# Dealing the ring's items to a unit's steps by engine time instead of by score columns

**Profiler page.** One profiled execution on the slowest core, in us unless ns is written; L12 is line 12 of the kernel. 1 busy time (PEld: TensorE's weight loads), 2 busy tenths in 40 slices (PEclk: granted clock), 3 DMA queues, 4 the chain that ended last, 5 costly groups with the idle time before them and its releaser, 6 DMA issues.

```text
span 1332.5 us, 26463 instructions
## 1 busy us (share of the span) xinstructions
PE 1277.4 (96%) x7524; PEld 615.1 (46%) x7524; DVE 1105.0 (83%) x2677; ACT 810.4 (61%) x1761; POOL 306.4 (23%) x440
## 2 busy tenths in 40 slices
PE   6799999999998999999999999999999999999998
PEld 4577777777775332333333233333333333333237
DVE  7989998989887999698898788889879888888603
ACT  2454454444443766766776676676766667667782
POOL 4634344444441110210101111021010111111112
PEclk9999999999999999999999999999999999999999
DMA  7022221211111430160080052025008006100003
GB/s 224 12 53 48 61 60 37 60 27 34 36 37 25 56 45 2 19 81 3 2 99 2 3 68 33 2 35 66 2 3 99 2 2 81 21 2 2 1 1 126
DMA packets 74488, 52.40 MB, mean 39 GB/s; under 512 B 54398, under 2 KB 68502, under 8 KB 74350
## 3 DMA queue, kind: packets, MB, share of 16 engines
q1 hardware_dynamic: 74350, 50.69, 22.5%
HBM read 33.51 MB, written 16.78 MB: 38 GB/s over the span
## 4 chain that ended last, share of the span: by engine, by line
PE 82%; DVE 10%; issue 3%; ACT 2%; POOL 1%; DMA 0%; DVEq 0%; SPq 0%; ACTq 0%; POOLq 0%
PE bank L879 20%; PE bank L828 19%; PE bank L857 14%; PE bank L705 10%; PE bank L737 6%; PE bank L698 4%; DVE chunk_max L1276 2%; PE bank L955 2%; PE bank L690 2%; DVE bank L1281 2%; PE bank L731 1%; ACT arena L1102 1%; PE bank L845 1%; PE bank L760 1%; PE bank L836 1%
## 5 line engine op out<-in xcount | busy, mean ns | idle before, releaser
L1276 DVE TENSOR_REDUCE chunk_max<-bank 128x1 f32<-128x512 f32 x768 | 504.9, 685 | 74.3 <-PE bank L828 70.8
L828 PE MATMUL bank<-arena 99*128 99x512 bf16 (+3 forms) x1212 | 419.1, 353 | 16.4 <-DVE chunk_max L1276 4.8
L857 PE MATMUL bank<-arena 102*128 102x512 bf16 (+3 forms) x1280 | 397.2, 349 | 6.3 <-ACT arena L1102 3.9
L1102 ACT ACTIVATE arena<-bank 128x512 f32<-128x512 f32 (+1 forms) x640 | 317.5, 585 | 127.7 <-PE bank L857 126.7
L828 PEld LDWEIGHTS bank<-arena 99*128 99x128 bf16 x1212 | 114.5, 97 | 380.7 <-DVE chunk_max L1276 174.0
L1281 DVE CUSTOM_DVE_ANT_0 bank<-bank,mask_row 128x128 f32<-128x128 f32 (+3 forms) x512 | 249.4, 496 | 33.7 <-PE bank L828 31.3
L1102 ACT ACTIVATE w_rest<-bank 128x512 f32<-128x512 f32 (+1 forms) x320 | 128.8, 474 | 79.3 <-PE bank L857 77.1
L1102 ACT ACTIVATE w_gate_up<-bank 128x512 f32<-128x512 f32 (+1 forms) x320 | 141.8, 543 | 51.2 <-PE bank L857 50.8
L857 PEld LDWEIGHTS bank<-arena 102*128 102x128 bf16 x1280 | 123.0, 98 | 105.3 <-ACT arena L1102 19.5
L879 PE MATMUL bank<-arena 128*32 128x512 f32 (+1 forms) x1280 | 164.0, 584 | 0.2
L705 PE MATMUL bank<-w_gate_up,arena 128*128 128x512 f32 (+1 forms) x512 | 161.9, 460 | 0.0
(11 more groups left out here) (127 smaller groups left out, 1381.2 us busy)
## 6 DMA issues: line engine op xcount, KB each, us to landing
arena<-qk_scratch SPq DMA_DIRECT2D x84, 256.0 KB
qk_scratch<-arena SPq DMA_DIRECT2D x96, 128.0 KB, 2.2
out_dram<-x_all SPq DMA_DIRECT2D x8, 512.0 KB, 2.9
arena<-qk_scratch SPq DMA_DIRECT2D x48, 64.0 KB, 3.0
x_all<-in_L_attn_x_dram SPq DMA_DIRECT2D x1, 2304.0 KB, 14.2
x_all<-in_L_attn_x_dram SPq DMA_DIRECT2D x1, 1536.0 KB, 10.6
arena<-neg_rows SPq DMA_DIRECT2D x96, 4.0 KB
arena<-alibi_dram SPq DMA_DIRECT2D x8, 96.0 KB
```

Of the source, the lines that this page charges most:

```text
L828: nc.tensor.matmul(ring_ps[slot][:, 0:keys], q_t[i][0:ROWS_MAX, h, t * P:(t + 1) * P], k_t[i][0:ROWS_MAX, h, c * GROUP:c * GROUP + keys], ...
L857: last = nc.tensor.matmul(score_ps[h][:, off:GROUP], k_t[i][0:ROWS_EXP, h, kb * P:(kb + 1) * P], q_t[i][0:ROWS_EXP, h, g * GROUP + off:(g ...
L1102: nc.scalar.activation(probs[step % PROB_BUFFERS][:, h, off:GROUP], score_ps[h][:, off:GROUP], ACT.Exp).then_inc(exped, 1)
L1276: V.tensor_reduce(dst, scores[:, 0:keys], AX.X, ALU.max).then_inc(taken, 1)
```

**Old kernel.**

| what | before |
|---|---|
| median of 3 runs | 1334.93 us |
| profiled execution | 1334.24 us, span 1332.5 us |
| PE busy | 1277.4 us (96%) |
| DVE busy | 1105.0 us (83%) |
| ACT busy | 810.4 us (61%) |
| POOL busy | 306.4 us (23%) |
| granted TensorE clock, mean | 0.996 |

**Computes.**

```python
q, k, v = (_lora(xn, W, A, Bm).reshape(B, T, H, DH).transpose(0, 2, 1, 3) for W, A, Bm in ...)
s = jnp.einsum('bhqd,bhkd->bhqk', q, k) / math.sqrt(DH)
s = s + slopes[:, None, None] * (i - j) + mask          # causal
p = jax.nn.softmax(s, axis=-1)
o = jnp.einsum('bhqk,bhkd->bhqd', p, v).transpose(0, 2, 1, 3).reshape(B, T, E)
attn = o @ Wp.T
# ffn: quantise xn and the weights to FP4 blocks of 16, silu(gate) * up, quantise, down
return x + attn + ffn
```

**Change tried.** The plan's cost of an item and the length of a step were columns of scores plus 64. Now an item has a cost in VectorE's nanoseconds and a fill in TensorE's; a step's length is the next step's scores, the step before's values and 240 ns, and the items' fill counts as time passed. Step 0 takes items too. The rule that sets an item behind a head's scores rounds otherwise.

```diff
-AHEAD_COST = 1.05
+def vector_ns(kind, q):
+    if kind == "neg":
+        return 420
+    t, _, c, keys = CHUNKS[q]
+    return 70 + keys / 0.96 + (5 if c == t // TPG else 0)
+
+def tensor_ns(kind, q):
+    return 400 if kind == "neg" else 6 + CHUNKS[q][3] / 2.4

-    cost = [(AHEAD_COST if ahead else 1.0) * (64 + (200 if kind == "neg" else CHUNKS[q][3])) for kind, ahead, q in items]
-    span = [GROUP - P * max(0, kb - TPG * g) + 64 for g, kb in STEPS]
-    steps = range(1, NSTEP)
-
-    heads_cost = 500
-    whole, work = sum(span[i] for i in steps), (sum(cost) + GROUPS * heads_cost) * (2.0 if last else 1.1 if first else 1.0)
+    cost = [vector_ns(kind, q) * (1.05 if ahead else 1.0) for kind, ahead, q in items]
+    fill = [tensor_ns(kind, q) for kind, _, q in items]
+    width = [GROUP - P * max(0, kb - TPG * g) for g, kb in STEPS]
+    span = [width[(i + 1) % NSTEP] * HPU / 2.4 + width[i - 1] * 4 / 2.4 + 240 for i in range(NSTEP)]
+    steps = range(0, NSTEP)
+
+    heads_cost, heads_fill = 700, 600
+    whole = sum(span[i] for i in steps) + sum(fill) + GROUPS * heads_fill
+    work = (sum(cost) + GROUPS * heads_cost) * (2.0 if last else 1.1 if first else 1.0)
...
         if i in turns:
             out[i].append(turns[i])
             done += heads_cost
+            seen += heads_fill
         while q < len(items) and (done * whole < seen * work or i == NSTEP - 1):
             out[i].append(items[q])
             done += cost[q]
+            seen += fill[q]
             q += 1
...
-                    after = [len(at) * (h + 1) // (HPU + 1) for h in range(HPU)] + [len(at)]
+                    after = [(len(at) * (h + 1) + 2) // (HPU + 1) for h in range(HPU)] + [len(at)]
```

**Predicted.** In the ring phase TensorE and VectorE hold each other up, neither the limit everywhere. Moving about six reductions nets 1.4 to 3 us a unit; seven units at 1.9 us give 13 us: 1321 us, range 1308 to 1334.

**Effect.** The edit saved 0.97% of the run time.

The changed kernel takes 1322.53 us (1318.03 to 1324.54, 4 runs) against 1334.31 us (1333.68 to 1336.94, 4 runs) before. The ratio is 0.9903, with a 95% interval of 0.9874 to 0.9932. Its profiled execution is the fastest of the four, 1318.03 us with a span of 1316.3 us. The mean granted clock over the span is 0.993 in it, and 0.982 in the slowest of the four.

The account below looks back on a forecast made before the run.

Parts of the forecast that it names:

- Seven units at 1.9 us: Whole kernel: each of seven units gains net 1.4 us, up to 3 us where pauses were real; together 13 us.
- Six reductions moved, each worth 0.59 us in a wide step and at most 0.35 us in a narrow one: Per unit, about six of 160 reductions leave wide steps, saving VectorE 3.5 us and costing TensorE at most 2.1 us.
- A step with a narrow own tile is charged for it although TensorE does the neighbours' work there: Diagonal steps: old plan gives them too few items, though TensorE does next scores and previous values there; no separate size.
- Where a unit ends and the next begins it [VectorE's busy time] falls to 15.01 and 13.89 of 20 us: Unit boundaries: VectorE's busy time falls there, against 92% in mostly wide steps; a sign of uneven dealing.
- The end is unchanged: Behind the last unit's items, where ScalarE's exponentials may be the limit: claimed no change; no size given.
- Slower, as the extra items in narrow steps starve ScalarE: Narrow steps: extra items delay scores, ScalarE starves and pays 1 us a unit, giving 1342 us; chance of slower 0.08.

**Why the time and its range were right, and which steps were not.**

**The main cause.** The gain comes from where the items stand: the score chunks that TensorE computes and VectorE reduces beside a unit's 40 steps. TensorE and VectorE take turns to hold each other up, through a ring of three banks, and the more even dealing took time out of both waits. In one middle unit VectorE's idle time fell from 15.1 to 11.8 us, and the waits of TensorE's weight loads for VectorE's reductions from 40.3 to 33.5 us, with the same work. The steps that got more items grew little, and those that gave items up shrank more. In one middle unit seven steps with 14 more items grew by 1.15 us, 0.08 us an item; ten steps with 12 fewer shrank by 3.06 us, 0.26 us an item; steps with unchanged numbers gave 1.59 us more. The unit fell from 109.13 to 105.03 us between ScalarE's copies of its last values, and from 108.81 to 105.49 us between two runs of value matmuls that unit 0 has no influence on. Two runs show that the places are the cause. The new dealing with the old rounding within a step has the whole of it, 104.79 us a unit and 1318.44 us in all. The old rule, changed only so that the last diagonal step of each group takes 3 or 4 items instead of 1 or 2, gives half of it, 107.00 us a unit and 1325.50 us in all.

**The forecast of 1321 us in 1308 to 1334: right.** 1322.53 us was measured, 0.9903 of before. The forecast gain of 13 us was 11.8. That it came so close is luck: the gain of a middle unit was forecast too small, and losses in the last unit and at the loop's jumps were not in the sum.

**"Seven units at 1.9 us": too small.** The six middle units gained 17.6 us together in the profiled executions, 2.9 each with the loop's jumps, and 3.3 to 4.1 us, by the mark, in a unit which has none. These are the two profiled executions, and the one after the change is its kernel's fastest, 4.5 us below the median. Where the other executions lose that, their traces would have to show. Another execution of the same plan for units 0 to 6, with only the last unit dealt otherwise, has nearly the same six middle units (640.77 against 640.95 us) but begins them 3.5 us later, so times differ by that much before unit 1 alone.

**"Six reductions moved, each worth 0.59 us in a wide step and at most 0.35 us in a narrow one": both prices too high, and the number too low.** Fourteen items entered seven steps and cost 0.08 us each, and leaving a step saved 0.26 us. The one was forecast from TensorE's duration and the other from VectorE's, as if each engine alone set the step. Before the change both engines had waits in the unit, 15.1 us for VectorE and 40.3 us for TensorE's weight loads, into which a part of an item can fall; which part does was not measured. These averages don't separate an item's price from the backlog that a step takes over: one step with one item more even shrank, by 0.56 us, behind a step with two fewer. What I left out are the steps whose numbers don't change: they gave 1.59 us, probably by a smaller backlog at their start.

**"A step with a narrow own tile is charged for it although TensorE does the neighbours' work there": true, and its size depends on what else is changed.** With each step's length taken from its own width and the rest of the change kept, the unit took 106.10 us, so that this is worth 1.07 us on top of the others (0.7 us by the value matmuls). Filling the last diagonal steps alone, on the old plan, is worth 1.5 to 2.1 us. Step 0 is worth 1.0 to 1.3 us on the finished plan: without it the unit took 106.34 us.

**"Where a unit ends and the next begins it [VectorE's busy time] falls to 15.01 and 13.89 of 20 us": one of the two is the jump.** The window with 13.89 us holds the loop's jump, at which VectorE stood idle for 2.7 us in one piece, and no dealing of items takes that out: after the change the same stretch has 15.18 us. At the boundary without a jump VectorE rose from 15.01 to 17.59 us.

**"The end is unchanged": wrong.** The last unit grew from 89.51 to 92.13 us. The factor of 2.0 for the last unit stayed, but what it is set against did not: the items' own time now counts in the length of the steps. So its items end in step 15 instead of step 20. They crowd the early steps, with up to 7 items in one, and the later steps, which could have hidden some, have none. Spread out to step 20 again by a factor of 1.65, the unit took 88.07 us and the kernel 1317.88 us.

**"Slower, as the extra items in narrow steps starve ScalarE": didn't come.** ScalarE's idle time in unit 1, summed over its timeline, fell from 33.3 to 28.9 us.

**A second place where gain is lost: the loop's jump.** The middle units run in a loop, and it jumps behind the second and the fourth of them. In the profiled executions, TensorE stands idle for 2.03 and 1.72 us at the two jumps before, and for 2.13 and 1.96 us after. The granted clock in 10 us from there on was 1.00 and 0.83 before, 0.83 and 0.66 after. The three steps at each jump together took 4.7 us longer than the same steps elsewhere before, and 8.4 us after. The clock goes with it: over ten kernels, one execution each, a jump costs 1.4 to 2.5 us with a clock of 1.00 behind it, 2.8 to 4.4 us with 0.83, and 4.8 to 5.1 us with 0.66. With the old plan and step 0 opened, the items in step 0 met VectorE behind its own jump. TensorE had a second pause of 1.14 us there, the clock was 0.66 at both jumps, and the kernel was slower, 1338.77 us, in spite of a shorter unit. But items in step 0 aren't the whole reason: the changed kernel with step 0 closed lost 8.6 us at its two jumps, with clocks of 0.66 and 0.83. The clock fell at 10 of 12 jumps with items in step 0 and at 4 of 8 without; what decides it stays open. The Trainium skill says in "TensorE: Matmul & The Clock Gate", section "Part 1: The HAM clock gate", that the clock gate's default state is throttled and that activity releases it; the rows agree in kind, as each fall of the clock at a jump follows such a pause, but not every pause brings one (2.03 us with a clock of 1.00 after it). On the pauses, the Trainium skill states in "Runtime: NRT & Kernel Launch", section "Instruction fetch mechanics", that a taken branch breaks sequential prefetch and can stall for a fetch; the 1.7 to 2.1 us of idle TensorE at the jump would fit that, and no run here shows the fetch itself.

**What stays open.** How the costs in nanoseconds and the fill (0.93 us a unit when put in after step 0 and the rounding) divide between them, as the parts interact; when the clock falls at a jump; and where the slower executions of the changed kernel lose their time.

**What to carry to other kernels.**

When work for a second engine is dealt between the steps of a first, measure what one item more costs in each kind of step by the distance between fixed marks in the trace: here 0.20 us in one narrow step (three items more, 0.61 us) against 0.44 us in a step that follows one (two items fewer, 0.88 us). A step's backlog goes into the next one, so check the sum over a whole unit. Move items along that difference, and count a step by what the engines do in it, not by its name. Then look at the ends again, since a factor that was tuned for the old measure (here the last unit's 2.0) means another thing under the new one, and at loop jumps, where added items can meet an engine that is not yet back.

**What the runs showed that I had not expected.**

- Most steps' lengths repeat within 0.03 us from unit to unit between jumps, so that a change in the order of a few items can be read from one profile, below what the total times resolve.
- Rounding within a step, the rule by which an item is set behind one head's scores or the next one's, is worth 0.95 us a unit on the old plan, 1.50 us on the old plan with step 0 opened and -0.24 us on the new one. The place of one item among four score matmuls counts only together with the neighbours.
- A plan that is faster in its undisturbed units (108.53 against 109.13 us) can be slower as a kernel (1338.77 us against 1335.77). In its trace two loop jumps with a clock of 0.66 behind them make the six middle units 2.9 us longer in sum.
- A mark that repeats within 0.03 us inside a loop can be 0.4 us off at the first pass, where it follows other work. It pays to measure a unit by two kinds of marks.
